# Decoder layer on one core: turning and normalising by blocks at four hand-overs

## The diff under test

The first batch's turns of `Osb` go to PSUM banks 0 to 3 in place of 4 to 7, and those of the first three quarters are issued before the last quarter's value products; the second batch's order stays. The banks of five turns of the second batch's states change with that. The turns of x1 and x2 wait for one block each, in place of all four. After the last expert, each block's statistics are aggregated at once, ScalarE computes its reciprocal deviation by itself, VectorE normalises it one block later, and the output of the second batch is stored as three blocks and one. The diff without the list of semaphore names, which gains `last_stats` and `last_rstd`:

```diff
@@ -223,7 +223,7 @@
             if isinstance(item, tuple):
                 kind, n = item
                 if b:
-                    return 1 + n % 3 if kind == "rep" else (2, 3, 1, 2, 3)[n]
+                    return 1 + n % 3 if kind == "rep" else (6, 7, 2, 3, 1)[n]
                 return (n + 3) % 4 if kind == "rep" else (7, 4)[n % 2]
             return FRONT[1].index(item) % 4 if b else FIRST_BANKS[item]
 
@@ -232,6 +232,9 @@
             if n < KEPT + 5:
                 return M[:].rearrange("p i j g -> p (i j g)")[:, (n - KEPT) * S:(n - KEPT + 1) * S]
             return (sq, qsq, beta, kinv)[n - KEPT - 5]
+
+        def row_bank(b):
+            return 4 * b
 
         def score_bank(b, i):
             return (6, 7, 0)[i % 3] if b == 0 else 6 + i % 2
@@ -352,10 +355,10 @@
                     loop_weights(1, i, k)
             for k in range(2):
                 second_weights(k, E - 2 + k, 2 * E - 3 + k, FC * (2 * E - 3 + k))
-            for b in range(B):
-                sp.wait_ge(s["fin_ready"], TB * (b + 1))
-                sp.dma_start(out[:, b], fin[:, b]).then_inc(s["out_done"], 16)
-            sp.wait_ge(s["out_done"], 16 * B)
+            for b, t0, t1 in ((0, 0, TB), (1, 0, TB - 1), (1, TB - 1, TB)):
+                sp.wait_ge(s["fin_ready"], TB * b + t1)
+                sp.dma_start(out[:, b, t0:t1], fin[:, b, t0:t1]).then_inc(s["out_done"], 16)
+            sp.wait_ge(s["out_done"], 16 * (B + 1))
 
         @block.tensor
         def _(pe):
@@ -454,8 +457,8 @@
                 inc(last, "attny_ready")
 
             def x1_transposes(b):
-                pe.wait_ge(s["x1_ready"], TB * (b + 1))
-                for t in range(TB):
+                for t in range(TB):
+                    pe.wait_ge(s["x1_ready"], TB * b + t + 1)
                     last = nc.tensor.transpose(PS[:, 4, t * P:(t + 1) * P], x1[:, t, :], ident)
                 inc(last, "x1T_ready")
 
@@ -520,12 +523,23 @@
                 elif st == 4:
                     head_values(b, qd)
 
+            def row_block(b, t, qd):
+                return nc.tensor.transpose(PS[:, row_bank(b) + t, qd * P:(qd + 1) * P],
+                                           Osb[:, qd, t * P:(t + 1) * P], ident)
+
+            def early_rows(b):
+
+                pe.wait_ge(s["p_ready"], 20 * b + 18)
+                pe.wait_ge(s["ox_sb"], NQ * b + NQ - 1)
+                for t in range(TB):
+                    for qd in range(NQ - 1):
+                        row_block(b, t, qd)
+
             def head_rows(b):
-                for t in range(TB):
-                    pe.wait_ge(s["ox_sb"], NQ * (b + 1))
-                    for qd in range(NQ):
-                        last = nc.tensor.transpose(PS[:, 4 + t, qd * P:(qd + 1) * P],
-                                                   Osb[:, qd, t * P:(t + 1) * P], ident)
+                pe.wait_ge(s["ox_sb"], NQ * (b + 1))
+                for t in range(TB):
+                    for qd in range(NQ - 1 if b == 0 else 0, NQ):
+                        last = row_block(b, t, qd)
                     inc(last, "xt_ready")
 
             def norm_transposes(b):
@@ -543,8 +557,8 @@
                 inc(last, "xy_ready")
 
             def x2_transposes(b):
-                pe.wait_ge(s["x2_ready"], TB * (b + 1))
-                for t in range(TB):
+                for t in range(TB):
+                    pe.wait_ge(s["x2_ready"], TB * b + t + 1)
                     last = nc.tensor.transpose(PS[:, 6, t * P:(t + 1) * P], x2[:, b, t, :], ident)
                 inc(last, "x2T_ready")
 
@@ -685,6 +699,8 @@
             for i in range(3):
                 scores(0, i)
             for i in range(20):
+                if i == 19:
+                    early_rows(0)
                 cross_step(0, i)
             head_rows(0)
             front(1, ("tr", 0))
@@ -1008,7 +1024,11 @@
                         gelu_chunk(1, u, c, r)
             for c in range(FC):
                 gelu_chunk(1, E - 1, c)
-            norm_tables(lambda b: layer_rstd(6))
+            nc.scalar.preload_act_table_set(LNEXP)
+            for t in range(TB):
+                act.wait_ge(s["last_stats"], t + 1)
+                step(A(rstd[:, t:t + 1], mv[:, t, 1:2], ACT.Ln, bias=epst[:, 1:2], scale=1.0))
+                step(A(rstd[:, t:t + 1], rstd[:, t:t + 1], ACT.Exp, scale=-0.5), "last_rstd")
 
         @block.gpsimd
         def _(pool):
@@ -1113,8 +1133,8 @@
             def flat(ap):
                 return ap.rearrange("p t d -> p (t d)")
 
-            def layer_stats(src=res, stats_done=False):
-                for t in range(0 if stats_done else TB):
+            def layer_stats(src=res):
+                for t in range(TB):
                     (step if t == TB - 1 else emit)(V.bn_stats(stats[:, t, :], src[:, t, :]))
                 for t in range(TB):
                     last = V.bn_aggr(mv[:, t, :], stats[:, t, :])
@@ -1280,7 +1300,7 @@
 
             def head_rows(b):
                 dve.wait_ge(s["xt_ready"], TB * (b + 1))
-                T = PS[:, 4:8, :].rearrange("p t (h w) -> p (t h) w", w=32)
+                T = PS[:, row_bank(b):row_bank(b) + TB, :].rearrange("p t (h w) -> p (t h) w", w=32)
                 step(V.reciprocal(rden[:], T[:, :, DH]))
                 tt(On, T[:, :, 0:DH], bc(rden[:], 2, DH), ALU.mult, "on_ready")
 
@@ -1447,11 +1467,10 @@
                 accumulate(1, u, gslot[:, u, :], r)
                 dve.wait_ge(s["acc_done"], r * TB + TB * (E + u + 1 - NKEPT))
 
-            def output(b, stats_done=False):
-
-                if not stats_done:
-                    sums_done(NKEPT, E * (b + 1) - NKEPT)
-                layer_stats(acc[:, b], stats_done)
+            def output(b):
+
+                sums_done(NKEPT, E * (b + 1) - NKEPT)
+                layer_stats(acc[:, b])
                 normalise(fin[:, b], "fin_ready", acc[:, b])
 
             output(0)
@@ -1461,14 +1480,24 @@
             accumulate(1, E - 2, gates[:, TB:, E - 2])
             dve.wait_ge(s["acc_done"], TB * (2 * E - 1 - NKEPT))
 
+            def last_rows(t):
+
+                dve.wait_ge(s["last_rstd"], t + 1)
+                dve.wait_ge(s["last_stats"], t + 1)
+                emit(V.tensor_scalar(fin[:, 1, t, :], acc[:, 1, t, :], mv[:, t, 0:1], rstd[:, t:t + 1],
+                                     ALU.subtract, ALU.mult), "fin_ready")
+
             for t in range(TB):
                 dve.wait_ge(s["last_y_ready"], t + 1)
                 V.scalar_tensor_tensor(acc[:, 1, t, :], PS[:, LAST_BANKS[t], t * P:(t + 1) * P],
                                        gates[:, TB + t, E - 1:E], acc[:, 1, t, :], ALU.mult, ALU.add).then_inc(
                                            s["acc_done"], 1)
                 dve.wait_ge(s["acc_done"], TB * (2 * E - 1 - NKEPT) + t + 1)
-                (step if t == TB - 1 else emit)(V.bn_stats(stats[:, t, :], acc[:, 1, t, :]))
-            output(1, stats_done=True)
+                step(V.bn_stats(stats[:, t, :], acc[:, 1, t, :]))
+                V.bn_aggr(mv[:, t, :], stats[:, t, :]).then_inc(s["last_stats"], 1)
+                if t:
+                    last_rows(t - 1)
+            last_rows(TB - 1)
 
 
 _OUTS = [((B, S, D), "float32")]
```

More of the change, by code:

```diff
@@ L195, in decoder_layer @@
         rep_ready rep_used rep_sb eliminated zeros_ready kk_ready tr_ready m_ready solved qsT_ready okv_ready oT_ready og_ready
-        ogsq_ready ogms_ready ogr_ready attn_ready attny_ready stats_ready rstd_ready x1_ready x1T_ready x1T_sb
+        ogsq_ready ogms_ready ogr_ready attn_ready attny_ready stats_ready rstd_ready last_stats last_rstd x1_ready x1T_ready x1T_sb
         xq_ready qh_ready ql_ready ms_ready mx_ready nmx_ready nm_ready mh_ready qm_ready sc_ready p_ready pv_done
```

## The program it belongs to

```python
x = _layernorm(x + _L0_attn_ref(x, ...))              # x1: recurrent attention, an 8x8 system solved per token and head
x = _layernorm(x + _L0_xattn_ref(x, ctx, ctx, ...))   # x2: cross attention, 16 heads of 8, 154 context rows
x = _layernorm(x + _L0_ffn_ref(x, ...))               # 16 experts, 4 chosen per token
...
scores = jnp.einsum('bhqd,bhkd->bhqk', q, k) * scale  # in _L0_xattn_ref
P = jax.nn.softmax(scores, axis=-1)
O = jnp.einsum('bhqk,bhkd->bhqd', P, v)
...
hidden = jax.nn.gelu(jnp.einsum('bld,efd->blef', x, w1) + b1, approximate=False)   # in _L0_ffn_ref
exp_out = jnp.einsum('blef,edf->bled', hidden, w2) + b2
```

## Where the time went without the edit

| | |
|---|---|
| time, median of 3 runs | 412.49 us (412.37 to 412.5) |
| the profiled execution's own time / its span | 412.0 us / 409.8 us |
| TensorE matmul busy | 351.2 us (86%) |
| TensorE weight load busy (overlaps matmul) | 262.0 us (64%) |
| VectorE busy | 276.3 us (67%) |
| ScalarE busy | 203.3 us (50%) |
| GpSimd busy | 120.3 us (29%) |
| input loads and stores over the span | 48 GB/s mean |

### Profiler output for the unedited kernel

How to read it: one execution, slowest core, us unless ns; L and a number is a source line. 1 busy time by engine, 2 the same in 40 slices (tenths; PEclk the granted TensorE clock), 3 DMA queues, 4 the chain that set the end, 5 groups by cost and what they waited for, 6 DMA issues and landing times. The chain is left out here.

```text
span 409.8 us, 6039 instructions
## 1 busy us (share of the span) xinstructions
PE 351.2 (86%) x1990; PEld 262.0 (64%) x1990; DVE 276.3 (67%) x523; ACT 203.3 (50%) x345; POOL 120.3 (29%) x111
## 2 busy tenths in 40 slices
PE   8996700887989779999897889899999999999994
PEld 4363200332543559999766578459989999999994
DVE  3799999877999889999877785463572322313215
ACT  2572692013448474454348524674876444444442
POOL 5809600000400008635222222002242443434400
PEclk9999655889999999999999998999999999999999
DMA  6000000000320001223111110101131313223220
GB/s 186 26 2 2 0 0 0 0 0 0 83 73 2 2 1 53 76 79 103 53 52 54 51 51 16 37 2 52 53 101 57 103 51 103 87 67 103 66 63 27
DMA packets 17110, 19.82 MB, mean 48 GB/s; under 512 B 6440, under 2 KB 8384, under 8 KB 17088
## 3 DMA queue, kind: packets, MB, share of 16 engines
q1 hardware_dynamic: 17088, 19.55, 15.8%
HBM read 19.01 MB, written 0.52 MB: 48 GB/s over the span
## 5 line engine op out<-in xcount | busy, mean ns | idle before, releaser
L624 PEld LDWEIGHTS PS<-wrep,hid 128*128 128x128 f32 x1024 | 133.8, 192 | 11.2 <-issue 1.7
L914 ACT ACTIVATE hid<-PS,b_sb 128x512 f32<-128x512 f32 x128 | 86.9, 688 | 104.9 <-PE PS L612 104.7
L624 PE MATMUL PS<-wrep,hid 128*128 128x128 f32 x1024 | 135.2, 276 | 0.4 <-ACT hid L914 0.4
L1081 POOL TENSOR_TENSOR w1H<-wrep,onesq 128x512 fp32r<-128x512 f32 x32 | 43.5, 1358 | 248.5 <-PE PS L612 191.0
L610 PE MATMUL PS<-x2H,w1H 128*128 128x512 f32 x126 | 60.9, 483 | 0.0
L1347 DVE SCALAR_TENSOR_TENSOR x<-PS,gslot,x 128x128 f32<-128x128 f32 x56 | 15.8, 344 | 60.1 <-PE PS L624 60.1
L611 PE MATMUL PS<-x2L,w1H 128*128 128x512 f32 x126 | 49.7, 394 | 0.0
L612 PE MATMUL PS<-x2H,w1L 128*128 128x512 f32 x126 | 49.5, 393 | 0.0
L1083 POOL TENSOR_TENSOR w1L<-wrep,w1H 128x512 fp32r<-128x512 f32 x32 | 46.3, 1446 | 2.5
L416 PE MATMUL PS<-xT_sb,wrep 128*128 128x512 f32 x52 | 28.5, 659 | 21.3 <-issue 21.0
L416 PEld LDWEIGHTS PS<-xT_sb,wrep 128*128 128x128 f32 x52 | 9.8, 209 | 30.7 <-issue 29.1
(11 more groups left out here) (242 smaller groups left out, 497.5 us busy)
## 6 DMA issues: line engine op xcount, KB each, us to landing
wrep<-in_w1T SPq DMA_DIRECT2D x32, 256.0 KB, 2.8
wrep<-in_w2T SPq DMA_DIRECT2D x32, 256.0 KB, 2.6
xT_sb<-in_xT SPq DMA_DIRECT2D x2, 256.0 KB, 3.2
x_sb<-in_xTok SPq DMA_DIRECT2D x1, 512.0 KB
b_sb<-in_b1T SPq DMA_DIRECT2D x32, 2.0 KB, 2.4
out<-x_sb SPq DMA_DIRECT2D x2, 256.0 KB, 2.8
xw_sb<-in_xw SPq DMA_DIRECT2D x1, 256.0 KB, 4.2
wqkv_sb<-in_wqkv SPq DMA_DIRECT2D x1, 192.0 KB, 2.2
```

Of the source, the lines that this page charges most:

```text
L624: last = mm(PS[:, y_bank(u) if bank is None else bank, t * P:(t + 1) * P], hid[:, u % 2, c, t * P:(t + 1) * P], w2_sb[:, u % 2, c, :], sta ...
L914: A(hid[:, u % 2, c, :], PS[:, h_bank(b, n), :], ACT.Gelu, bias=b1_sb[:, u % 2, c:c + 1]).then_inc(s["gelu_ready"], 1)
L1081: Gp.tensor_tensor(chunks(w1H), chunks(w1_sb), bc(onesq[:], 1, FC), ALU.mult).then_inc(wh_ready[k], 1)
```

## Timing with the edit

The kernel now needs 0.88% less time.

The kernel after takes 408.59 us (median of 6 runs, 408.37 to 409.67); before takes 412.43 us beside it. The ratio is 0.9912, with a 95% interval from 0.989 to 0.9934: 3.84 us less by the medians, where 1.8 us less were forecast.

A forecast was written before the change was run, and what follows sets the result against it. VectorE's chain was taken to bound the first batch and TensorE's the rest. Turns 1.0 us, end 0.9 us, softmax turns minus 0.1 us made 1.8 us less: 410.7 us, range 410.0 to 411.8 us.

The forecast's parts named there:

- four hand-overs: Turns of x1 and x2, softmax sums, last rows: each bounded by another engine than the one relieved; 1.8 us together.
- the end: Last rows after the last expert: last issue 0.6 us earlier, store landing 0.3 us sooner, 0.9 us gained.
- the early softmax turns: Softmax sums: at most 0.22 us to be had, last quarter's values pushed back some 0.3 us; nothing or 0.1 us lost.
- the sum: Whole kernel: 1.0 + 0.9 - 0.1 = 1.8 us gained.
- the landing of the last store: Kernel's end: 64 KB in place of 256 KB should land 0.3 us sooner.
- the base: Whole kernel: the one fixed time of before, 412.49 us, from which 1.8 us were taken to give 410.7 us.
- Turning x1 and x2 by blocks: x1 of both batches, x2 of the first: three of four turns hide under VectorE, 0.35 us each, 1.0 us.
- four waits: Before the turns of x1 and x2: TensorE stands still for the normalised rows, 5.6 us in both batches.
- The last issue: Last store: issued 0.6 us earlier, as three normalisations (0.83 us) and three aggregations (0.29 us) leave the end.
- the last block's sum: Last rows: VectorE does 0.10 + 0.28 us more per block, idle 0.21 us before; last block some 0.6 us late.

## Review

### Why the prediction was right in its way and wrong in its size

The main cause of the measured gain: four hand-overs were shortened, and that is worth some 2.3 us of the 3.84 us. Three turns of x1 and x2 by blocks give 0.33 us each, 1.0 us; the end gives 1.33 us in the span and 0.2 us behind it; the early softmax turns lose 0.2 us. With the turns of x1 and x2 alone the kernel took 410.51 us and with the end alone 410.36 us, beside 412.07 us of before. In a repeat of both kernels the mean spans lie 2.15 us apart, about what the parts add up to in the span.

The other 1.5 us don't show in the traces of the hand-overs, and their cause stays open. They are as large as one stretch in which TensorE runs at 1.2 GHz, 1.4 to 1.6 us where TensorE leads. They are also as large as the 1.65 us by which eight traces differ before the first hand-over. Of the six runs first compared, the profiled one had such a stretch at 293 us and a span of 407.8 us, and the others have spans of 406.4 to 407.0 us. They left no trace, and their granted clocks don't settle it: 0.951 to 0.960 where the profiled run has 0.952, and the shortest span, 406.4 us, has 0.951.

Two steps failed: in the sum the landing of the last store, which was put too low, and ahead of the sum the base, taken as one fixed time. Point by point:

- Turning x1 and x2 by blocks, forecast 0.35 us at three places, 1.0 us in all: right. Measured 0.33 us at each, and with these turns alone 0.91 us were still there at the last table load, so VectorE's and TensorE's chains do carry it on. The wait of 5.6 us that the forecast read as four waits counts weight loads and matmuls separately; the matmuls waited 2.3 us, once in each batch. The sum didn't use it.
- The early softmax turns, forecast as nothing or 0.1 us lost, since VectorE waited only 0.22 us for the sixteen turns: right in kind. The wait went, and another of 0.56 us came, for the last quarter's values behind the twelve turns. Alone, the part took 412.43 us against 412.07 us, within the interval; its trace is 0.1 to 0.2 us later.
- The end, forecast 0.9 us: too small, it gave 1.5 us. The term that was mis-sized is the landing, put at 0.3 us sooner for 64 KB in place of 256 KB, for which no row was given. The store landed in 1.6 us in place of 2.3 us, 0.7 us sooner, and 0.2 us more fell behind the span. The last issue came 0.65 us earlier, close to the 0.6 us forecast, but by other sizes: the last block's sum was 0.33 us late and not 0.6 us, and 0.98 us left the path from there to the issue, and not 1.12 us. (The forecast's own terms, 0.83 + 0.29 - 0.6, make 0.5 us.)
- These sizes bring the sum from 1.8 to some 2.3 us, so to 410.2 us, inside the range given (410.0 to 411.8 us). The step that left the range is the base: the sum was taken off 412.49 us as if every execution of the kernel before were alike, and the spread was put at nothing without a reason. 31 spans of the kernel before go from 408.3 to 412.8 us, far more than the gain that was to be forecast, and they go with the granted clock: 408.5 and 408.8 us at 0.958, 412.7 and 412.8 us at 0.939. The trace before showed 3.4 us at half clock from 245 us on, behind TensorE's wait of 1.74 us, and the forecast passed over it.
- Whether the change itself moves the clock isn't shown. With that wait filled by idle matmuls and nothing else changed, the clock behind it stayed full in the one execution that was profiled, and the work there came 1.22 us sooner; the times (411.39 against 412.07 us) don't decide. With the change in place and some 0.7 us of repeated work in front of that wait, the low stretch was there in the profiled execution and the mean span rose by 2.0 us, more than the work put in; but the mean granted clock, 0.953, is that of the change without the repeated work. And in all four traces in which the clock held at 245 us, it fell at 293 us.
- The Trainium skill ("TensorE: Matmul & The Clock Gate", section "Part 1: The HAM clock gate") says that the point at which the clock rises varies from run to run of one kernel. The granted clocks of the 31 executions of the kernel before, 0.939 to 0.958, agree.
- A range that allows for one stretch more or less around 410.2 us, 1.5 us on either side, would go down to 408.7 us. That just misses the 408.59 us of the first comparison and holds the 409.38 us of the repeat.

### What to carry to other kernels

A hand-over in which one engine waits for the last of several blocks, and the next engine waits for the first, gives back at most the time of all blocks but one (0.33 us measured for three turns of 0.14 us): count it only where the engine behind it waits too. Before a small gain is forecast, look for the stretches at half clock in the trace and in the spans of the runs, and let the range hold one more or less. Compare parts by landmarks within the traces when the times spread by several microseconds: the end gave 1.33 and 1.34 us in two traces, and the way from x1 of the first batch to x1 of the second repeats to some 0.15 us.

### What the runs showed that was not expected

- The granted clock fell to half at 293 us although TensorE was busy for 3.98 of the 4 us before: it had done turns, and twelve matmuls of 16 columns, which the kernel before did at full clock. At 245 us it fell behind a wait of 1.74 us in the trace of before and not in that of after, with the same wait of 1.74 us in both.
- The eight traces differ by up to 1.65 us in the first 95 us, before anything of the change has run.
- A store of 64 KB issued some 0.8 us behind one of 192 KB landed in 1.6 us; a store of 256 KB by itself took 2.3 us. The Trainium skill ("DMA: Bandwidth & Descriptors", section "Anatomy of one DMA") gives a fixed part of about 2.0 us, fitted to transfers from another issuing path; here the whole transfer took less, and the measurement decides.
- What follows the span isn't fixed: 2.14 us with one store of 256 KB at the end, 1.93 us with 64 KB last, and in some executions of before 3.0 to 3.8 us.
